# An attention and expert layer: the first gathered expert's rows written plainly, its residual row added by VectorE

### What is the reference?

```python
x = L0_attn_x                                   # 16 x 256 tokens of 128, fp32
x = layernorm(x + attention(x))                 # 16 heads of 8, keys and values from a latent of 32
# experts: each of E = 8 takes the k = 1024 tokens with the highest gates out of n = 4096
S = sigmoid(xt @ Wg).T
G, I = top_k(S, k)
ex = xt[I]
hid = gelu(einsum('ekh,ehf->ekf', ex, W1) + b1) # h = 128, f = 512
out = (einsum('ekf,efh->ekh', hid, W2) + b2) * G[..., None]
new_x = zeros_like(xt).at[I.reshape(-1)].add(out.reshape(-1, h))
x = layernorm(x + new_x)
```

### Which lines change?

For expert 0 the eight indirect DMAs write their rows into `summed` without adding. VectorE makes those rows as the scaled output plus the gathered row (`taken`, which holds what `summed` holds at that place so far), in one fused instruction in the place of the scaling. The other five sparse experts keep the scatters that add.

```diff
                 for c in range(CHUNKS):
                     pool.wait_ge(y_made, 8 * e + c + 1)
                     passed(pool, pool_waits)
-                    g.indirect_dma_start(summed, bass.IndirectOffsetOnAxis(ap=index[:, e, c:c + 1], axis=0),
-                                         y_out[:, side, c], None, compute_op=ALU.add).then_inc(added[side], 16)
+                    at = bass.IndirectOffsetOnAxis(ap=index[:, e, c:c + 1], axis=0)
+                    if e == 0:
+                        g.indirect_dma_start(summed, at, y_out[:, side, c], None).then_inc(added[side], 16)
+                    else:
+                        g.indirect_dma_start(summed, at, y_out[:, side, c], None, compute_op=ALU.add).then_inc(added[side], 16)
...
                 for c in range(4):
                     ch = 4 * hb + c
-                    v.tensor_scalar(y_out[:, side, ch], y_sum[:, hb, c], gates[:, side, ch:ch + 1],
-                                    None, ALU.mult).then_inc(y_made, 1)
+                    if e == 0:
+                        v.scalar_tensor_tensor(out=y_out[:, side, ch], in0=y_sum[:, hb, c], scalar=gates[:, side, ch:ch + 1],
+                                               in1=taken[:, side, ch, 0:D], op0=ALU.mult, op1=ALU.add).then_inc(y_made, 1)
+                    else:
+                        v.tensor_scalar(y_out[:, side, ch], y_sum[:, hb, c], gates[:, side, ch:ch + 1],
+                                        None, ALU.mult).then_inc(y_made, 1)
```

### What did one profiled run look like?

The page is one execution under the profiler, slowest core; times in us unless marked ns, Lnnn a source line. Parts: engine busy times, 40 slices in busy tenths (PEclk is TensorE's granted clock), DMA queues, the critical chain, the costliest instruction groups (busy, mean ns, idle before and its releaser), DMA issues.

```text
span 534.8 us, 10903 instructions
## 1 busy us (share of the span) xinstructions
PE 469.5 (88%) x3911; PEld 383.7 (72%) x3911; DVE 329.4 (62%) x874; ACT 296.0 (55%) x587; POOL 270.7 (51%) x360
## 2 busy tenths in 40 slices
PE   5999999989999999999984797999999969999900
PEld 4777777767777777777763576889889859999900
DVE  5577776766767677687765797773123423444284
ACT  3267777757777677777763342454545433444325
POOL 9460534326343253531236400685887888787461
PEclk9999999999999999999999699899999999999965
DMA  3422233474433323233021100112433334233435
GB/s 90 79 66 56 52 76 87 109 168 73 89 87 72 76 67 80 54 82 82 23 61 43 40 21 1 29 46 46 85 61 62 41 46 62 47 36 31 85 99 156
DMA packets 48605, 35.65 MB, mean 67 GB/s; under 512 B 5704, under 2 KB 43624, under 8 KB 48552
## 3 DMA queue, kind: packets, MB, share of 16 engines
q1 hardware_dynamic: 39656, 28.18, 22.2%
q0 software_dynamic: 8448, 6.49, 9.0%
q10 hardware_dynamic: 448, 0.28, 0.3%
HBM read 12.46 MB, written 9.57 MB: 41 GB/s over the span
## 4 chain that ended last, share of the span: by engine, by line
PE 66%; DVE 11%; POOL 6%; DMA 6%; issue 4%; ACT 3%; SPq 1%; ACTq 0%; POOLq 0%; DVEq 0%
PE banks L1197 12%; PE banks L1134 12%; PE banks L1117 11%; PE banks L1097 10%; POOL summed L784 5%; PE banks L1184 3%; PE banks L1186 3%; PE banks L1185 3%; PE banks L1048 3%; PE banks L1026 2%; DVE v_stage L1497 2%; DMA v_flat<-x_table,index 2%; DMA summed<-v_flat,index 1%; PE banks L1072 1%; PE banks L1058 1%
## 5 line engine op out<-in xcount | busy, mean ns | idle before, releaser
L1344 DVE TENSOR_REDUCE row_max<-banks 128x2 f32<-128x512 f32 x256 | 166.1, 679 | 54.6 <-PE banks L1097 53.8
L888 ACT ACTIVATE probs<-banks 128x512 f32<-128x512 f32 x256 | 141.0, 595 | 28.4 <-PE banks L1117 26.6
L940 ACT ACTIVATE hT_flat<-banks,b_cols 128x512 f32<-128x512 f32 x112 | 76.7, 689 | 101.1 <-PE banks L1186 100.0
L1097 PE MATMUL banks<-k_pad,q_stack 96*128 96x256 f32 x512 | 118.1, 315 | 1.3 <-DMA k_pad<-k_lo 1.3
L1117 PE MATMUL banks<-q_stack,k_pad 100*128 100x256 f32 (+3 forms) x512 | 106.0, 289 | 5.4 <-ACT probs L888 2.2
L1197 PE MATMUL banks<-w_buf,hT_flat 128*128 128x128 f32 x896 | 107.8, 278 | 0.0
L1197 PEld LDWEIGHTS banks<-w_buf,hT_flat 128*128 128x128 f32 x896 | 106.1, 195 | 1.4
L1097 PEld LDWEIGHTS banks<-k_pad,q_stack 96*128 96x128 f32 x512 | 82.0, 196 | 9.0 <-issue 6.5
L784 POOL DMA_INDIRECT summed<-v_flat,index x48 | 77.1, 1607 | 20.9 <-issue 13.1
L1117 PEld LDWEIGHTS banks<-q_stack,k_pad 100*128 100x128 f32 (+3 forms) x512 | 78.7, 190 | 11.4 <-issue 8.1
L772 POOL DMA_INDIRECT v_flat<-x_table,index x48 | 53.4, 1112 | 32.9 <-issue 31.7
(11 more groups left out here) (229 smaller groups left out, 648.0 us busy)
## 6 DMA issues: line engine op xcount, KB each, us to landing
q_stack<-q_hi SPq DMA_DIRECT2D x32, 128.0 KB, 3.3
w_buf<-in_L_ffn_W SPq DMA_DIRECT2D x16, 256.0 KB, 3.6
k_pad<-k_hi SPq DMA_DIRECT2D x60, 64.0 KB
x_table<-rows SPq DMA_DIRECT2D x16, 136.0 KB, 2.5
rows<-in_L_attn_x SPq DMA_DIRECT2D x8, 256.0 KB, 3.0
q_stack<-q_lo SPq DMA_DIRECT2D x16, 128.0 KB, 3.4
summed<-rows SPq DMA_DIRECT2D x16, 128.0 KB, 2.8
probs<-summed SPq DMA_DIRECT2D x4, 512.0 KB, 6.1
```

What stands on the lines that cost most here:

```text
L888: s.activation(probs[:, h % 8], ps_second[:, h % 2], ACT.Exp, scale=SCALE).then_inc(exp_done, 1)
L940: s.activation(hT[:, i % 2, f], banks[:, up_bank(i, f)], ACT.Gelu, bias=b1_cols[:, FBLK * e + f:FBLK * e + f + 1]).then_inc(gelu_done, 1)
L1097: mm = t_.matmul(ps_first[:, h % 3, i * SEQ:(i + 1) * SEQ], q_stack[0:ROWS_1, n % 2, side, t, i * P:(i + 1) * P], k_pad[0:ROWS_1, n % 2, c ...
L1344: v.tensor_reduce(row_max[:, c, 2 * t:2 * t + 2], ps_first[:, h % 3].rearrange("p (i j) -> p i j", i=2), AX, ALU.max).then_inc(first_free, 1)
```

### How long did it take before?

| | before |
|---|---|
| median of three runs | 536.3 us |
| profiled execution, its own time | 536.4 us |
| its span | 534.8 us |
| TensorE busy | 469.5 us (88%) |
| VectorE busy | 329.4 us (62%) |
| GpSimd busy | 270.7 us (51%) |
| the 48 scatters on GpSimd (L784) | 77.1 us busy, 1607 ns mean |
| the 48 gathers on GpSimd (L772) | 53.4 us busy, 1112 ns mean |

### Did it help?

The kernel now needs 0.68% less time.

The changed kernel takes 533.71 us (median of 12 runs, 531.66 to 537.74), the kernel before 537.43 us (median of 12, 534.17 to 543.19). The ratio is 0.9932, 95% interval 0.9903 to 0.996: 0.68% of 537.43 us, 3.7 us faster, between 2.1 and 5.2 us. The profiled execution has a span of 532.2 us, where before had 534.8 us.

A forecast was written before the change was run, and what follows sets the result against it. GpSimd, issuing indirect DMAs back to back, was taken to set the pace where the change acts. Its 4.2 us saved were to reach the end: 536.3 - 4.2 = 532.1 us, range 529.8 to 536.4 us.

The forecast's parts named there:

- Plain scatter priced as a gather: Expert 0's eight scatters on GpSimd: each plain one estimated at 0.95 us, like a gather, instead of 1.55 us.
- Lateness reaches the end through expert 4's gathers: TensorE, idle 5.12 us at 440.24 us for expert 4's rows: GpSimd's lateness becomes TensorE's, and through the last expert the end's.
- 4.2 us at the next gather: GpSimd after expert 0's scatters: the next gather starts at 377.5 us instead of 381.77 us, 4.2 us earlier.
- TensorE gains what GpSimd gains: At expert 4, TensorE's idle 5.12 us shrink by GpSimd's 4.2 us, and the last expert's blocks come 4.2 us earlier.
- a scatter costs the same whether it adds or not: Rival at expert 0's scatters: a plain one also holds GpSimd 1.55 us, time stays 536.3 us; no separate chance given.

### Why was the prediction nearly right, and where 4.2 us became less?

**The cause.** The gain is the time that GpSimd no longer spends on expert 0's scatters: 0.97 us for a plain one of 128 rows, 1.55 us for one that adds. With the plain scatters alone, without VectorE's part (expert 0's tokens then lack their residual row), the kernel took 533.55 us; with VectorE's add alone, the scatters still adding, 536.36 us (ratio to before 0.9993); with the whole change 533.71 us, where before had 537.43 us. With the whole change and 3.4 us of fills and waiting put on GpSimd behind these scatters, it took 536.83 us (ratio 1.0012). So no gain from the DMA's lighter work shows here, and what counts is when GpSimd comes to the next gather.

**Plain scatter priced as a gather.** The forecast took 0.95 us for it; it measured 0.97 us. That price held.

**Lateness reaches the end through expert 4's gathers.** The forecast saw TensorE's 5.12 us of idle time there as the place where GpSimd's time becomes the kernel's. It held as to the place: the idle time fell to 3.19 us. Counted from expert 0's first scatter, the last gather of expert 4's first half came 3.65 us earlier. The idle time fell by 1.9 us only, since TensorE also came there 1.7 us sooner, mostly as smaller waits for gathered rows at experts 2 and 3 went away (0.79 and 0.37 us before).

**4.2 us at the next gather.** This term was too large: 2.90 us. The forecast let GpSimd go on at the moment in which VectorE had the first row of the second half, and at the full pace. VectorE's four fused instructions began at 371.84 us and took 1.14 us, so the first row stood at about 372.1 us, an estimate from a quarter of that time; GpSimd's scatter began 0.85 us later, at 372.98 us, and took 1.45 us instead of 0.97 us. The 0.85 us and the further 0.48 us are the 1.3 us that are missing. The 0.48 us are not the price of the wait: a VectorE operation that makes `k_pad` ran from 372.89 to 373.58 us, over the start of this scatter. With VectorE's shorter scaling put back that operation ended 0.40 us into the scatter instead of 0.60 us, and the scatter took 1.24 us; where only 0.07 us of such an operation ran over the start, an adding scatter behind a wait of 2.56 us took its usual 1.55 us (in the run with the gap at expert 4 filled); and an adding scatter with no wait ahead of it, at 477.35 us in the changed kernel, took 2.06 us with VectorE's work over its first 0.60 us. That the operation holds up the scatter is read from these rows; no run moved it on purpose. On the way from there to expert 4 the gain grew from 2.90 to 3.65 us, as GpSimd's rows in between took 0.75 us less in all; one gather alone, at 414.04 us, had taken 1.62 us before, and its counterpart took 1.02 us.

**TensorE gains what GpSimd gains.** This step failed. The forecast let TensorE's idle 5.12 us shrink by all that GpSimd gained and let the last expert come as much earlier; it left out the clock. In the traces the turning of expert 4's first half came 3.6 us earlier, that of the second half 2.2 us, as did the last expert's first scatter. While TensorE waits, its granted clock falls from 1.00 to 0.50; before, it was back 3.1 us after the work resumed, after the change 6.0 us, and the block from turning to turning took 9.71 us instead of 8.30 us. With the gap filled by twelve products of no use the clock stayed at 1.00 and the block took 6.86 us. That kernel's trace was 1.9 us shorter from expert 0's first scatter to the end, but its median, 533.72 us, was that of the change: what the slow clock costs the timed runs isn't shown by it. With expert 1's scatters plain too (its rows then overwrite what lay there), so that no gap was left, the block took 6.79 us and the kernel 528.27 us. The Trainium skill ("TensorE: Matmul & The Clock Gate", section "Why this matters for your kernels") warns of longer idle gaps between bursts of matmuls, behind which the clock is at its lower level; the traces agree, with 0.50 behind gaps of 5.1 and 3.2 us and 1.00 behind one of 0.48 us.

**The sum.** Forecast were 532.1 us, 4.2 us less than a median of 536.3 us. The trace accounts for 2.2 to 2.3 us: 2.9 us at the next gather, 3.6 us at expert 4, less 1.4 us for the clock. The medians give 3.7 us, with 2.1 to 5.2 us inside the interval, and the fastest runs differ by 2.5 us (534.17 and 531.66 us). That the medians come so near to 4.2 us is in part luck: two terms of the forecast were too large, and the trace accounts for no more than 2.3 us behind expert 0's first scatter. That no change could come of it, because a scatter costs the same whether it adds or not, is refuted by the 0.97 us.

### What carries over to other kernels?

Where one engine issues indirect DMAs back to back, its time per DMA is the price, and a scatter of 128 rows that adds costs it 1.55 us against 0.97 us plain: where another engine can do the addition in idle time, the first scatter onto known rows can be plain. A saving on such an engine is counted from where it next waits, with the time from the ready data to the first DMA added (here 0.85 us, and 0.48 us more with a VectorE operation over its start), and followed to the engine that it makes wait. A gap of TensorE costs its own length and the slow work behind it, so a gap that is shortened but not closed may give part of the gain back, and closing it can pay twice: with expert 1's scatters plain as well, which spoils its rows and serves only as a test, 4.6 us of GpSimd's time (eight times 0.58 us) took 5.4 us off the median. Filling the gap with useless products did not move the median (533.72 us).

### What did the runs show of the hardware that was not expected?

- A shorter gap on TensorE had longer slow work behind it: 6.0 us at the clock of 0.50 behind 3.19 us of idle time, 3.1 us behind 5.12 us. With the plain scatters alone the gap was 3.14 us and the block took 9.73 us; with VectorE's add alone and with GpSimd made late the gap was 4.46 us and the block took 8.48 and 8.49 us. So two of these five traces have the long slow block and three the short one. In the two the clock fell 0.8 us before the work resumed, in the three between 0.4 us before and 0.1 us after; what sets the length was not tried. The Trainium skill ("TensorE: Matmul & The Clock Gate", Part 1) says that the chip's watch on activity runs freely, so that the point at which the clock changes can differ; no run here shows whether that is the reason.
- An adding scatter makes more packets: the queue of GpSimd's DMAs had 8,448 before and 7,552 after for the same 6.49 MB, 112 fewer for each of the eight. From 366 to 380 us the DMA engines were busy for 0.53 of the time before and 0.34 after. With the plain scatters kept and GpSimd made late, the kernel took 536.83 us (ratio 1.0012), so no part of this in the time shows.
- The way to expert 0's first scatter differs between executions, whatever the kernel. The three profiled ones with a granted clock of 1.00 over the first 30 us reached it at 366.2 to 366.6 us, two with 0.77 at 368.7 and 369.2 us; of two with 0.89 one came at 365.9 and one at 368.2 us, so the mean clock of that stretch alone doesn't tell it.
